# Dot-product stages with eight samples per matmul in a DLRM forward pass on eight cores

**Trace summary.** One profiled execution on the slowest core, in us unless ns is written; L12 is line 12 of the kernel. 1 busy time (PEld: TensorE's weight loads), 2 busy tenths in 40 slices (PEclk: granted clock), 3 DMA queues, 4 the chain that ended last, 5 costly groups with the idle time before them and its releaser, 6 DMA issues.

```text
span 472.0 us, 11966 instructions; the slowest of 8 cores (466.4 to 472.0 us)
## 1 busy us (share of the span) xinstructions
PE 419.3 (89%) x4604; PEld 323.2 (68%) x4604; DVE 424.6 (90%) x630; ACT 420.3 (89%) x495; POOL 314.8 (67%) x174
## 2 busy tenths in 40 slices
PE   1886969899989889998899979999888999899996
PEld 1554647578866667876778657786656877567895
DVE  6799898999999999999999999899999899999232
ACT  3896979999999999999999999999999999996134
POOL 3005777677888878568888888878868746785000
PEclk9987998999999999999999998999998999999999
DMA  7786797675676765667757667577676674817000
GB/s 196 258 277 205 202 330 219 157 211 165 203 214 178 209 171 156 209 160 218 211 171 208 182 162 222 139 212 194 153 210 168 190 210 109 213 13 215 2 1 1
DMA packets 41909, 84.06 MB, mean 178 GB/s; under 512 B 28142, under 2 KB 28271, under 8 KB 41724
## 3 DMA queue, kind: packets, MB, share of 16 engines
q1 hardware_dynamic: 22396, 78.03, 51.3%
q0 software_dynamic: 19456, 5.25, 11.4%
HBM read 80.06 MB, written 0.59 MB: 171 GB/s over the span
## 4 chain that ended last, share of the span: by engine, by line
PE 42%; ACT 31%; issue 16%; DMA 5%; DVE 4%; SPq 1%; ACTq 0%; DVEq 0%
PE ps L561 25%; ACT absolute L720 13%; ACT counts L711 10%; PE ps L547 7%; PE ps L603 6%; DMA raw_first<-counted 3%; ACT parts L727 3%; DMA raw_last<-counted 2%; ACT staging L771 2%; PE ps L623 2%; ACT slots L761 2%; DVE feats L398 1%; ACT lo_part L736 1%; PE ps L615 1%; DVE parts L954 1%
## 5 line engine op out<-in xcount | busy, mean ns | idle before, releaser
L500 POOL DMA_INDIRECT rows<-table,look x160 | 311.1, 1945 | 116.2 <-issue 71.8
L561 PE MATMUL ps<-counts,parts 128*128 128x256 fp8e3 x2156 | 285.2, 280 | 0.2 <-ACT counts L711 0.2
L711 ACT CAST counts<-ps 128x990 int32<-128x990 f32 (+1 forms) x198 | 219.9, 1138 | 12.8 <-PE ps L547 11.3
L561 PEld LDWEIGHTS ps<-counts,parts 128*128 128x128 f16 x2156 | 196.7, 97 | 50.6 <-ACT counts L711 0.4
L547 PE MATMUL ps<-onehot_c,onehot_p 60*128 60x99 bf16 x1892 | 81.3, 213 | 32.1 <-ACT counts L711 19.9
L547 PEld LDWEIGHTS ps<-onehot_c,onehot_p 60*128 60x128 bf16 x1892 | 50.9, 97 | 66.3 <-ACT counts L711 34.3
L954 DVE SCALAR_TENSOR_TENSOR parts<-raw_last,coef,parts 128x1792 f16<-128x1792 f32 (+1 forms) x44 | 81.1, 1846 | 1.1 <-ACT parts L727 0.7
L954 DVE SCALAR_TENSOR_TENSOR parts<-raw_first,coef,parts 128x1792 f16<-128x1792 f32 (+1 forms) x44 | 81.3, 1848 | 0.8 <-ACT parts L727 0.4
L904 DVE TENSOR_TENSOR onehot_p<-iota_by_lane,place 128x1280 bf16<-128x1280 bf16 (+1 forms) x110 | 81.3, 739 | 0.7
L720 ACT ACTIVATE absolute<-raw_first 128x1792 bf16<-128x1792 f32 (+1 forms) x43 | 64.9, 1509 | 7.3 <-DMA raw_first<-counted 7.1
L720 ACT ACTIVATE absolute<-raw_last 128x1792 bf16<-128x1792 f32 (+1 forms) x43 | 64.9, 1509 | 3.1 <-DMA raw_last<-counted 2.8
(11 more groups left out here) (61 smaller groups left out, 183.4 us busy)
## 6 DMA issues: line engine op xcount, KB each, us to landing
raw_first<-counted SPq DMA_DIRECT2D x33, 896.0 KB
raw_last<-counted SPq DMA_DIRECT2D x33, 896.0 KB
raw_first<-counted SPq DMA_DIRECT2D x11, 448.0 KB
raw_last<-counted SPq DMA_DIRECT2D x11, 448.0 KB
rows<-table,look POOLq DMA_INDIRECT x160
slots<-zeros SPq DMA_DIRECT2D x4, 512.0 KB
wt<-w_top SPq DMA_DIRECT2D x1, 1792.0 KB, 8.6
bottom_cols<-bottom_rest SPq DMA_DIRECT2D x1, 579.5 KB
```

Source lines behind the costliest of these rows:

```text
L500: nc.gpsimd.indirect_dma_start(rows[:, n % RING, l % SUMS, :], None, tables[n // TILES], bass.IndirectOffsetOnAxis(ap=look[:, n, l:l + 1]. ...
L561: mm = nc.tensor.matmul(acc[t % 2][:, 0:B], parts[:, j, :], count_bytes[t % 2][:, j % COLS, 0:B, j // COLS], start=(j == 0), stop=(j == SP ...
L711: nc.scalar.copy(counts[t % 2][:, :, u * UG * GS:(u * UG + g) * GS].rearrange("p c (g h s) -> p h g c s", h=HALVES, s=HS), unit_ps[n % 2][ ...
```

**Timings so far.**

| what | value |
|---|---|
| time, median of 3 runs | 474.56 us (473.16 to 475.55) |
| the profiled execution's own time | 473.54 us |
| its span, slowest core (of 466.4 to 472.0) | 472.0 us |
| granted TensorE clock, mean of that core | 0.978 |
| TensorE matmuls busy | 419.3 us (89%) |
| VectorE busy | 424.6 us (90%) |
| ScalarE busy | 420.3 us (89%) |
| GpSimd busy | 314.8 us (67%) |
| chain that ended last, by engine | PE 42%, ACT 31%, issue 16%, DMA 5%, DVE 4% |

**Task.**

```python
x = mlp(dense_x, bot)                                  # 13 -> 512 -> 256 -> 64, relu
pooled = vmap(lambda tab, ix: take(tab, ix, axis=0).sum(axis=1))(tables, indices)   # 26 tables 12500 x 64, 20 rows a bag
Tcat = concatenate([x[:, None, :], transpose(pooled, (1, 0, 2))], axis=1)           # 27 vectors of 64 a sample
Z = einsum('bim,bjm->bij', Tcat, Tcat)
li, lj = tril_indices(27, k=-1)
R = concatenate([x, Z[:, li, lj]], axis=1)             # 64 + 351 features
return mlp(R, top)                                     # 415 -> 512 -> 256 -> 1, sigmoid at the end
```

**Modification.** In the first four dot-product stages no more than 15 vectors are needed as weights. Vectors 0 to 14 now sit in the even slots and the later ones in the odd slots; a matmul of these stages takes the even slots of eight samples (128 weight columns with a stride of two elements) and the newest vectors of eight samples, twice as many columns. A stage of four vectors has 64 feature rows instead of 128, so that the stages share chunks: there are six feature chunks instead of seven. The staging layout, the samples' order (indices permuted on the host) and the DMA to and from memory follow from this, with eight DMAs out of 16 partitions each instead of four out of 32. The fifth stage and the last two keep four samples. The zeros of `slots` and `newest` are written by three GpSimd memsets instead of six DMAs from a tile of zeros. In the first period three of the four magnitude sums of table 2 come two units later, and the reduction over them, in all periods, comes in unit 8 instead of 7. Not shown: the matching strides of the last copies to `feats`, of the last matmuls of the first top layer, of the dense slot, and the weights' packing on the host.

```diff
...
     return order
+EVEN_SLOTS = 15
+OCTET_STAGES = 4
+def slot_place(c):
+    return 2 * c if c < EVEN_SLOTS else 2 * (c - EVEN_SLOTS) + 1
+def feature_place(stage):
+    if stage == 0:
+        return 0, 64
+    return ((stage + 1) // 2, (stage + 1) % 2 * 64) if stage < OCTET_STAGES else (stage - 1, 0)
 def stage_columns(stage, last):
...
-    QUARTETS = P // 4
+    CHUNKS = FCH - 1
+    CHUNK_ROWS = [96, P, 64] + [P] * (CHUNKS - 3)
...
     w_top1 = inp("w_top1", [P, M1, NTOP[2]])
...
-                for k in range(FCH - 2)]
+    SAMPLES_OF = [8 if k < OCTET_STAGES else 4 for k in range(FCH)]
+    assert stage_columns(OCTET_STAGES - 1, PAIRED)[-1][0] <= EVEN_SLOTS and slot_place(PAIRED) < QUAD
+    products = [nc.dram_tensor(f"products{k}", [SAMPLES_OF[k], len(stage_columns(k, PAIRED)), P // SAMPLES_OF[k],
+                                                B // SAMPLES_OF[k]], F32).ap() for k in range(FCH - 2)]
     ctx = ExitStack()
...
         bt2 = top_cols[0:1, TOP_COLS - 1:TOP_COLS]
-        zeros = sb(ctx, "zeros", [P, BANK])
...
         HEAD_SPREAD_AFTER = 5
...
+        first_abs_slot = {0: (1, 2), 1: (1, 3), 3: (2, 0), 6: (2, 1), 7: (2, 2), 8: (2, 3)}
         DENSE_PERIOD, DENSE_SLOT = 2, 5
...
+        ROWMAX_SLOT, SPREAD_SLOT, TOP_SLOT, EXP_SLOT, SCALE_SLOT = 8, UNITS, UNITS + 1, UNITS + 1, UNITS + 2
...
-        def staging_of(stage):
-            n = len(stage_columns(stage, PAIRED))
-            return staging[:, 0:4 * n * TILES * QUARTETS].rearrange("p (k h x) -> p k h x", h=TILES, x=QUARTETS)
+        def staging_half(stage, half):
+            n, samples = len(stage_columns(stage, PAIRED)), SAMPLES_OF[stage]
+            own = staging[:, 0:samples * n * TILES * P // samples]
+            if samples == 8:
+                own = own.rearrange("p (k h y) -> p k h y", h=TILES, y=OCTETS)
+                return own[:, :, :, half * OCTETS // 2:(half + 1) * OCTETS // 2].rearrange("p k h y -> p h y k")
+            own = own.rearrange("p (k h b y) -> p k h b y", h=TILES, b=2, y=OCTETS)
+            return own[:, :, :, :, half * OCTETS // 2:(half + 1) * OCTETS // 2].rearrange("p k h b y -> p h b y k")
+        def product_half(stage):
+            n, samples = len(stage_columns(stage, PAIRED)), SAMPLES_OF[stage]
+            own = banks[gram_bank][:, 0:P // samples // 2 * TILES * samples * n]
+            if samples == 8:
+                return own.rearrange("p (y h k) -> p h y k", h=TILES, k=samples * n)
+            return own.rearrange("p (y b h k) -> p h b y k", b=2, h=TILES, k=samples * n)
         def copy_pairs(copy, half, samples, done):
...
-                        [dst.shape[0], dst.shape[1], BANK])).then_inc(slots_zeroed, 16)
-                slot_blocks = slots[:, :, :].rearrange("p s k -> p (s k)").rearrange("p (a x) -> p a x", x=BANK)
-                blocks = P * QUAD // BANK // NP
-                sp.wait_ge(zeros_made, 1)
                 for q in range(NP):
                     load_chunk(3, q)
-                    zero(slot_blocks[:, q * blocks:(q + 1) * blocks, :])
-                    if q < TILES:
-                        zero(newest[q * D:(q + 1) * D, TILES - 1 - q, :, :, :].rearrange(
-                            "p s k i -> p (s k i)").rearrange("p (a x) -> p a x", x=BANK))
...
-                    n = len(stage_columns(stage, PAIRED))
-                    for k in range(4):
-                        own = staging[QUAD * k:QUAD * (k + 1), k * n * B // 4:(k + 1) * n * B // 4]
-                        sp.dma_start(products[stage][k].rearrange("i r y -> r i y"),
+                    n, samples = len(stage_columns(stage, PAIRED)), SAMPLES_OF[stage]
+                    rows, width = P // samples, n * B // samples
+                    for k in range(samples):
+                        place = k % 4 * 2 + k // 4 if samples == 8 else k
+                        own = staging[rows * k:rows * (k + 1), k * width:(k + 1) * width]
+                        sp.dma_start(products[stage][place].rearrange("i r y -> r i y"),
                                      own.rearrange("r (i y) -> r i y", i=n)).then_inc(products_kept, 16)
                 def load_feats(stage):
-                    sp.wait_ge(products_kept, 16 * 4 * (stage + 1))
-                    quads = [quad for c, quad in stage_columns(stage, PAIRED)]
-                    own = feats[QUAD * quads[0]:QUAD * (quads[-1] + 1), stage, :]
-                    sp.dma_start(own.rearrange("p (h k x) -> p h k x", h=TILES, k=4),
+                    n, samples = len(stage_columns(stage, PAIRED)), SAMPLES_OF[stage]
+                    sp.wait_ge(products_kept, 16 * sum(SAMPLES_OF[:stage + 1]))
+                    block, row = feature_place(stage)
+                    own = feats[row:row + n * P // samples, block, :]
+                    sp.dma_start(own.rearrange("p (h k x) -> p h k x", h=TILES, k=samples),
                                  products[stage].rearrange("k i r (h x) -> (i r) h k x", h=TILES)).then_inc(
                         feats_loaded, 16)
...
                                         base=0, pattern=[[-1, P]], channel_multiplier=1).then_inc(consts_ready, 1)
-                nc.gpsimd.memset(zeros[:, :], 0.0).then_inc(zeros_made, 1)
                 pool.wait_ge(consts_ready, CONSTS)
+                nc.gpsimd.memset(slots[:, :, :], 0.0).then_inc(slots_zeroed, 1)
+                for h in range(TILES):
+                    pool.wait_ge(slots_zeroed, 1 + h)
+                    nc.gpsimd.memset(newest[h * D:(h + 1) * D, TILES - 1 - h, :, :, :], 0.0).then_inc(slots_zeroed, 1)
+                pool.wait_ge(slots_zeroed, 1 + TILES)
                 pool.sem_inc(pool_waited, 1)
                 pool.wait_ge(look_in, 16)
                 pool.sem_inc(pool_waited, 1)
...
                     n = len(stage_columns(stage, PAIRED))
-                    w = TILES * 4 * n
-                    count = QUARTETS // 2
+                    samples = SAMPLES_OF[stage]
+                    w = TILES * samples * n
+                    count = P // samples // 2
                     for i in range(count * part // GRAM_STEPS, count * (part + 1) // GRAM_STEPS):
-                        x = half * count + i
-                        last = nc.tensor.matmul(banks[gram_bank][:, i * w:(i + 1) * w],
-                                                slots[:, 4 * x:4 * x + 4, :].rearrange("p k s -> p (k s)"),
-                                                newest[:, :, 4 * x:4 * x + 4, stage % 2, 0:n], start=True, stop=True)
+                        first = (half * count + i) * samples
+                        left = slots[:, first:first + samples, :].rearrange("p k s -> p (k s)")
+                        if samples == 8:
+                            left = left[:, ::2]
+                        last = nc.tensor.matmul(banks[gram_bank][:, i * w:(i + 1) * w], left,
+                                                newest[:, :, first:first + samples, stage % 2, 0:n],
+                                                start=True, stop=True)
                     if part == GRAM_STEPS - 1:
                         last.then_inc(grams_ready, 1)
...
                 def first_top(m, k):
-                    nc.tensor.matmul(banks[m][:, 0:B], wt0[:, k, m * P:(m + 1) * P], feats[:, k, :],
+                    own = slice(0, CHUNK_ROWS[k])
+                    nc.tensor.matmul(banks[m][:, 0:B], wt0[own, k, m * P:(m + 1) * P], feats[own, k, :],
                                      start=(k == 0), stop=False)
...
                 pe.wait_ge(top_in, 16 * (1 + len(top_loads)))
                 pe.wait_ge(feats_loaded, 16 * (FCH - 2))
-                early_top = [(m, k) for m in range(M1) for k in range(FCH - 2)]
+                early_top = [(m, k) for m in range(M1) for k in range(CHUNKS - 2)]
...
                         act.wait_ge(grams_ready, 2 * min(stage, FCH - 2))
-                    columns = [c for c, quad in stage_columns(stage, PAIRED)]
+                    places = [slot_place(c) for c, quad in stage_columns(stage, PAIRED)]
                     for h in range(TILES):
                         own = slice(h * D, (h + 1) * D)
-                        last = nc.scalar.copy(slots[own, :, columns[0]:columns[-1] + 1],
-                                              newest[own, h, :, stage % 2, 0:len(columns)])
+                        last = nc.scalar.copy(slots[own, :, places[0]:places[-1] + 1:2],
+                                              newest[own, h, :, stage % 2, 0:len(places)])
                     last.then_inc(slots_set, 1)
                 def stage_products(stage, half):
                     act.wait_ge(grams_ready, 2 * stage + half + 1)
                     if stage > 0:
-                        act.wait_ge(products_kept, 16 * 4 * stage)
-                    n = len(stage_columns(stage, PAIRED))
-                    count = QUARTETS // 2
-                    nc.scalar.copy(
```

(65 more changed lines are left out.)

**Estimate beforehand.** TensorE, ScalarE and VectorE were taken to bound each mid-kernel table period almost equally. Gains of 2 us (middle), 1.7 (end) and 2 (beginning) sum to 5.7; less a little, 469.3 us was predicted, range 464 to 474 us.

**Effect.** New time over old: 0.9962, so close to no change.

| | before | changed |
|---|---|---|
| median of 20 runs | 473.73 us | 471.64 us (470.16 to 473.05) |
| ratio to the kernel before, 95% interval | | 0.9962 (0.9946 to 0.9977) |
| spans of the eight cores in the profiled execution | 466.4 to 472.0 us | 467.3 to 471.5 us |

The change makes the kernel 0.38% faster, about 1.8 us; 1.1% was forecast. The ratio is estimated from the fast executions alone, without the one of 494.87 us before, so it is not quite the quotient of the two medians.

What follows compares the result with a forecast made beforehand.

Steps and rivals of the forecast that it cites:

- octets and six chunks: Middle and end: eight samples per matmul in half stages, and six feature chunks instead of seven; together put at 3.7 us.
- zeros: Beginning: zero writes leave the DMA queues between the fourth table's chunks, where ScalarE waited 2.8 us; 2 us gained.
- later magnitudes: Magnitude sums and their reduction placed later: said to shift work and cut a wait or two, with no size given.
- small discount for freed time that meets the next limit: Whole kernel: a little taken off the 5.7 us sum, because freed time may meet the next limit at once.
- The middle: Periods with half an octet stage (eight samples per matmul): 0.25 us gained in each of eight half stages, 2 us.
- what halving the instructions takes off TensorE: Middle: halving a half stage's 32 instructions at 259 ns each frees 4.1 us of TensorE, nearly all of it hidden.
- ScalarE's work would not change: Middle: ScalarE gets no less work, since the copy of the products moves as many PSUM columns as before.
- The end: First top layer: 28 instructions instead of 36, 8 x 0.216 = 1.7 us less, on the path.
- The rival with a lower clock: TensorE, idler, gets a lower clock: five more periods of 21.0 us, near 479 us; slower by over 0.5%: chance 0.08.

**Why the prediction was wrong.**

**The outcome and its cause.** The change was forecast 1.1% faster (469.3 us) and came out 0.38% faster (471.64 us, ratio 0.9962, interval 0.9946 to 0.9977). Its central part, eight samples per matmul and six feature chunks, gained about what was forecast. What ate the gain is a small piece beside it: three of the four magnitude sums of table 2, moved two units later in the first period. With those sums and the reduction put back the changed kernel had a ratio of 0.9902 (0.9871 to 0.9933; 468.3 us); with the later units alone the kernel before became slower, 474.8 us (ratio 1.0056, 1.0025 to 1.0087). So they cost 2.8 us one way and 2.6 us the other.

In ratios turned into us, the forecast's sum and what came: octets and six chunks 3.7 forecast, 4.2 measured; zeros 2 forecast, 0.4 measured, which the intervals do not tell from nothing; later magnitudes 0 forecast, a loss of 2.8 measured. After a small discount for freed time that meets the next limit the forecast gain was 5.3 us; the measured one was 1.8.

**The step that failed most: "the later magnitudes shift work and cut a wait or two".** It was given no price, and not looked up. ScalarE's last sum of table 2 feeds VectorE's reduction, and this feeds TensorE's spread of the bound (a multiplication that brings it to all partitions), which stands in TensorE's program ahead of the next table's products. Put in unit 8, the sum comes behind the high part of table 1 on ScalarE; VectorE stood still for 4.82 us, where it had waited 2.09, and TensorE for 4.26 us, where it had not waited, once (core 1). The granted clock shows the rest: on core 1 it was 1.00 (2.4 GHz) from 44 to 52 us while TensorE worked without a pause, 0.77 in the mean over the four microseconds in which it worked 0.10 us, and 0.50 (1.2 GHz) from 56 to 60 us, so that eleven matmuls took 2.55 us instead of 1.42. The Trainium skill, TensorE: Matmul & The Clock Gate, section "What's actually happening", says of this clock that "the default state is throttled, and activity releases the throttle"; the trace agrees, 0.50 behind the pause and 0.88 in the next four microseconds.

**The reduction one unit later in every period: harmless in the time.** TensorE waits about 1 us for it in some 15 places. With the sums put back and the reduction left late the kernel took 467.69 us, no slower than with both put back (468.3 us).

**The middle, forecast at 2 us: the size right, in part by luck.** Three engines bound a period almost equally. With octets and six chunks alone, zeros by DMA and magnitudes as before, the stretch from the second table's end to the last one's (between ScalarE's copies of the low part of their sums) took 360.1 us against 362.4 before, and the kernel 468.64 us (ratio 0.9911, 0.9878 to 0.9943), which is 4.2 us faster where middle and end together had been put at 3.7. Two readings behind the 2 us were wrong.

The first is what halving the instructions takes off TensorE: 4.1 us was forecast, 16 instructions at 259 ns. But the instructions overlap, and all 32 were busy 4.2 us together in the row that was read. In the mean of the cores TensorE's busy time in such a period fell from 18.6 to 17.2 us, by 1.4 us, and the period went from 19.2 to 18.7 us.

The second is that ScalarE's work would not change. Its copies of the products did not, but its copies of the newest vectors to `slots`, every second place now, took 0.90 us instead of 0.74 (64 x 512) and 0.63 instead of 0.42 (64 x 256). There are eight in the four octet stages, 1.4 us together on an engine that bounds the periods. The four periods that hold them got longer by 0.3 to 0.4 us each, 1.5 us in all; the eight periods with most of a half stage each got shorter, 3.9 us in all. That the stride is what makes these copies longer is not shown: in the three later stages, also with a stride, they took 0.63 us instead of 0.75.

**The end, forecast at 1.7 us: direction right, size wrong.** It brought 0.6 us. The sum took eight instructions less at the old 0.216 us each, but two of the chunks now have 96 and 64 rows, and the loads of 64-row weights, and those behind them, begin 0.33 us late, six times. With all chunks at 128 rows (the added ones zero) the stretch from the last copy of a low part to the end took 25.9 us, against 27.1 in the changed kernel and 27.7 before: 1.8 us, as the sum had it. The Trainium skill, TensorE: Matmul & The Clock Gate, section "LDWEIGHTS (loading the stationary operand)", states that a load of fewer rows takes as long as a full one. In this trace a load of 64 rows took about 0.15 us and one of 128 rows 0.19, so the loads are not dearer by themselves; what a load overlaps with decides here. The Trainium skill, same page, section "The mechanism", lists that loads overlap matmuls in flight only where their row groups differ, and names a background weight buffer as the other case. The first of these does not fit this trace, since loads of 128 rows follow each other under running matmuls without a gap, and the measurement decides.

**The zeros, forecast at 2 us: gained and given back.** Written by GpSimd (3.5 us for `slots`, at a time when it is idle) instead of DMA they brought the second copy of a low part forward from 77.6 to 76.0 us. But the stretch behind it got 1.8 us longer, and the time is the same (468.3 against 468.64 us). In two later periods ScalarE now stands idle 0.5 and 1.0 us more in the mean of the cores, most of it for table chunks, and these periods are 0.5 and 1.1 us longer: the kernel is ahead of its loads. The forecast had the wait that goes and not those that come. This is read from one execution of each kernel and was not tested by a run of its own.

**The rival with a lower clock.** It was named as the way to a slower kernel, at 479 us, if five more periods took 21.0 us instead of 19.0. It came true in small. In the period from 345 to 365 us the mean granted clock was below 1.00 on one core of eight before (0.95) and on seven in the changed kernel (0.91), and the period behind it took 20.0 to 20.5 us on those cores, against 18.7 to 18.9 on the others. That is one period and not five, and the time is that of the slowest core, which was such a core before too. With it and the head's fall the mean clocks of the dies were 0.976 and 0.980, against 0.989 and 0.991 before, and 0.987 and 0.982 with the magnitudes put back.

**What to carry to other kernels.**

Price every line of a change, the ones that "only shift work" above all: follow what the moved instruction releases on two more engines, and look where the consumer stands in its program. Do not multiply the mean duration of overlapping instructions by their number; take the busy time of the group. Where several engines bound a period equally, work taken from one shows only as far as the others idle, and a slightly longer copy on one of the others costs its full length. Time gained in the head holds only if the loads can keep up.

Before cutting a matmul to the rows that hold data, look at its neighbours: filling with zeros to full height made the end 1.2 us shorter here than two short chunks.

**What the runs showed of the hardware.**

- An f32 matmul instruction with 64 moving columns lasted 256 ns, with 32 columns 259 ns; they overlap, 32 of the latter with a busy time of 4.2 us. Taking the 128 weight columns with a stride of two f32 elements left the weight load at 195 ns, against 190.
- ScalarE's copies of 64 x 512 f32 into every second place took 0.90 us in three stages and 0.63 us in three others, and 0.73 to 0.77 us into adjacent places; what tells the first two apart is not shown.
- Weight loads of 64 rows between loads of 128 or 96 rows, and the loads behind them, start 0.33 us late each; between 96 and 128 rows there was no gap.
- A pause of 4.26 us of TensorE was followed by eleven matmuls in 2.55 us instead of 1.42, at a granted clock of 0.50.
- GpSimd filled 128 x 4096 f32 in 3.51 us and 64 x 1024 f32 in 0.95 us.
